# Two-layer transformer kernel: attention 1 forms its turned input, q, k and row stacking one iteration earlier, behind the routing

## The chip, the cores and the metric

The kernel runs on one core of one Trainium2 chip. The metric is device time in microseconds (us), the lower the better. One launch computes the whole batch of 32 sequences.

## The reference

Per sequence (256 tokens of width 128) two layers are computed, each an attention and a feed-forward part, each behind a layer norm and with a residual:

```python
x = L0_attn_x                                   # (32, 256, 128)
x = x + _L0_attn_ref(_layernorm(x), W_qkv, b_qkv, W_proj, b_proj)      # 16 heads of 8, causal softmax
x = x + _L0_ffn_ref(_layernorm(x), Wg, Wu, Wd, Wr, temperature)        # 8 experts, all computed, weighed by the routing
x = x + _L1_attn_ref(_layernorm(x), Wq, Wk, Wv, Wo, slopes, power)     # s/(|s|+1), then ((s+1)/2)**power, ALiBi, causal
x = x + _L1_ffn_ref(_layernorm(x), w_gate, w_up, w_down)               # blockwise FP4 quantise and dequantise, SiLU gate
...
inh = jax.nn.sigmoid(x @ Wr / temperature)      # the routing of the first feed-forward part, (tokens, 8)
dist = jnp.abs(inh - GOLDEN_CENTER)
w = jnp.exp(-dist / 0.1) * in_zone              # and a fallback on the two best experts
```

The chain for one sequence is attention 0 ("a0"), experts ("f0"), attention 1 ("a1"), FP4 feed-forward ("f1").

## The kernel before, in words

The program is a software pipeline written out by hand. Every engine runs a function `body(i, par)` for i from -3 to 35; bodies 5 to 28 are a hardware loop of two bodies a turn, the others are written out. In body i, each part works on a different sequence: `nn = i + 2` has its first norm turned and its q and k of attention 0 made, `nx = i + 1` has the row maxima of attention 0 computed (`max_pair` on TensorE, `read_max` on VectorE), `a0 = i` runs attention 0 and its routing, `f0 = i - 1` the experts, `a1 = i - 2` attention 1, `t1 = i - 3` the end of attention 1 and the first half of the FP4 part, `f1 = i - 4` its second half. There is no scheduler: the order in which the calls stand in each engine's `body` is the order of its queue, and semaphores (`wait_ge`, `then_inc`) join the engines.

What the change touches:

- `turn_x(2, ...)` (two TensorE transposes of the normalised input of attention 1, line 462), `copy_xT(2, ...)` (ScalarE, line 891), `make_qk("a1", ...)` (TensorE, lines 470 to 472), `copy_qk("a1", ...)` (ScalarE, line 900), `rest` and `split` (VectorE, lines 1183, 1191, 1194), which cut q and k into three bf16 parts, and `keep_parts` and `stack` (SP, lines 357, 373, 374): two DMAs to DRAM and twelve back into the stacked operands QS and KS.
- The small PSUM bank `MB` (tile `mm_b`). It holds, one after the other, the turned x of three norms, q and k of attention 1, both v, both normalised outputs and projections, the routing logits, the turned hidden of the FP4 part and its result. Each user waits until the one before it has been read.
- `route` (TensorE, line 628), `route_exp` (ScalarE, line 946), `route_dist` and `route_weights` (VectorE), which make the expert weights of sequence a0.
- Attention 1 per pair of heads p: `scores1` (TensorE, lines 540, 543), `a1_abs` and `a1_rcp` (ScalarE: absolute value, logarithm, exponential, lines 916, 922, 924), `g_pair` (VectorE, line 1240), `square` (ScalarE, line 929), a mask on GpSimd, `values("a1", ...)`. `scores1` of pair p waits for `g_pair` of pair p - 2.
- `keep_streaming` and `stream_early` (lines 615, 622): groups of three bf16 matmuls whose results nobody reads. 24 and 5 of them stand in each body, before and after the change.
- `place_rows` on SP (line 348): 28 DMAs that write constant rows into the stacked operands, once, in body -2. They wait for three rows that ScalarE spreads (`spread_slopes`, line 881).

Of the kernel before, what the change touches and what calls it, by code (L numbers as in the profile page):

```python
# [70 lines left out]
def build(nc, B, x, wq0, wk0, wv0, bq0, bk0, bv0, wo0, bo0, wg, wu, wd, wr, temp,  # L71
          wq1, wk1, wv1, wo1, slopes, power, fg, fu, fd, out):
    ctx = ExitStack()
    with ctx:
# [235 lines left out]
        def _(sp):  # L310
# [88 lines left out]
            def body(i, par):  # L399
                nn, nx, a0, a1, f1 = i + 2, i + 1, i, i - 2, i - 4  # L400
# [23 lines left out]
        def _(pe):  # L424
# [20 lines left out]
            def turn_x(i, n, bank):  # L445
# [8 lines left out]
                elif i == 2:  # L454
                    pe.wait_ge(f1_y, count(n - 3))
# [18 lines left out]
            def make_v(a, n, par):  # L474
# [197 lines left out]
            def f1_turn(n, t):  # L672
                if t == 0:
# [3 lines left out]
                    pe.wait_ge(s_eneg, count(n + 4))  # L677
# [14 lines left out]
            def body(i, par):  # L692
# [4 lines left out]
                if active(f1):  # L697
                    f1_up(f1)
                if active(a1):
                    turn_x(2, a1, MB)  # L700
                if active(t1):
                    values("a1", t1, 2)
                if active(a0):
                    scores0(a0, par, 0)
                if active(a1):
                    make_qk("a1", a1, par)
                if active(nn):
                    turn_x(0, nn, MA)
                if active(f0):
                    ups(f0, 0)  # L710
                if active(t1):
                    values("a1", t1, 3)
                if active(f0):
                    ups(f0, 1)
                if active(t1):
                    turn_out("a1", t1)
                if active(a1):
                    make_v("a1", a1, par)
                if active(a0):
                    scores0(a0, par, 1)  # L720
                if active(nn):
                    make_qk("a0", nn, par)
                if active(f0):
                    ups(f0, 2)
                if active(a0):
                    scores0(a0, par, 2)
                if isinstance(i, int) and i == -2:
                    turn_fp4_weights()
                if active(f0):
                    ups(f0, 3)  # L730
                if active(a0):
                    scores0(a0, par, 3)
                if active(t1):
                    turn_normalised("a1", t1)
                if active(a0):
                    values("a0", a0, 0)
                if active(t1):
                    project("a1", t1)
                if active(a0):
                    scores0(a0, par, 4)  # L740
                    values("a0", a0, 1)
                if active(nx):
                    max_pair(nx, odd, 0)
                if active(a0):
                    scores0(a0, par, 5)
                if active(f0):
                    downs(f0, 0)
                    downs(f0, 1)
                if active(nx):
                    max_pair(nx, odd, 1)  # L750
# [10 lines left out]
                if active(a0):  # L761
                    values("a0", a0, 2)
                    values("a0", a0, 3)
                if active(t1):
                    stream_early(t1, 3)
                if active(a1):
                    scores1(a1, par, 1)
                if active(t1):
                    stream_early(t1, 3)
                if active(nx):  # L770
                    max_pair(nx, odd, 2)
                if active(t1):
                    stream_early(t1, 3)
                if active(a0):
                    turn_out("a0", a0)
                if active(t1):
                    stream_early(t1, 3)
                if active(a1):
                    scores1(a1, par, 2)
                if active(t1):  # L780
                    stream_early(t1, 3)
                if active(a0):
                    turn_normalised("a0", a0)
                    keep_streaming(a0, 3)
                    project("a0", a0)
                    keep_streaming(a0, 3)
                if active(a1):
                    scores1(a1, par, 3)
                if active(a0):
                    keep_streaming(a0, 3)  # L790
                if active(nx):
                    max_pair(nx, odd, 3)
# [6 lines left out]
                if active(a1):  # L799
                    scores1(a1, par, 4)  # L800
                if active(a0):
                    keep_streaming(a0, 3)
                if active(nx):
                    max_pair(nx, odd, 4)
                if active(a0):
                    keep_streaming(a0, 3)
                if active(t1):
                    turn_x(3, t1, MB)
                if active(a0):
# [3 lines left out]
                if active(a0):  # L813
                    keep_streaming(a0, 3)
                if active(a1):
                    scores1(a1, par, 5)
                if active(a0):
                    keep_streaming(a0, 3)
                if active(nx):
                    max_pair(nx, odd, 6)  # L820
                if active(a0):
                    keep_streaming(a0, 3)
                if active(a1):
                    values("a1", a1, 0)
                if active(a0):
                    keep_streaming(a0, 3)
                    turn_x(1, a0, MB)
                    keep_streaming(a0, 3)
                if active(nx):
                    max_pair(nx, odd, 7)  # L830
                if active(a0):
                    keep_streaming(a0, 3)
                    route(a0)
                    keep_streaming(a0, 3)
                if active(a1):
                    scores1(a1, par, 6)
                if active(a0):
                    keep_streaming(a0, 3)
                if active(a1):
                    scores1(a1, par, 7)  # L840
                if active(a0):
# [840 lines left out]
```

## Time and profile before

| | |
|---|---|
| median of 3 runs | 1881.56 us (1881.1 to 1886.54) |
| the profiled execution | 1880.81 us, span 1879.1 us |
| TensorE matmul busy | 1653.4 us (88% of the span) |
| VectorE busy | 1403.6 us (75%) |
| ScalarE busy | 1390.7 us (74%) |
| GpSimd busy | 810.1 us (43%) |
| mean granted TensorE clock | 0.972 of 2.4 GHz |

The span runs from the first to the last instruction. Busy shares are means over start, steady bodies and end, and TensorE's share holds the matmuls of `keep_streaming` and `stream_early`. In the profile of before, line numbers are those of the program before; in the changed program the lines of ScalarE's and TensorE's functions lie one to seven lines away.

### The profile page before, as it was taken

To read this page: it belongs to the slowest core of one execution; us is meant where nothing else is said; L and a number is where in the kernel's file an instruction comes from. 1 tells how busy PE (TensorE), PEld (TensorE's weight loads), DVE (VectorE), ACT (ScalarE), POOL (GpSimd) and SP (SyncE) were. 2 spreads that over 40 slices of the span, in tenths; PEclk is the share of its full clock that TensorE was granted. 3 is DMA by queue.
4 is the path that set the end of the run, shared out by engine and by line. 5 is a ranking of instruction groups with operands and counts; after the bars stand their busy time and mean duration, and the time that the engine had idled before them with its cause. 6 is when DMAs were issued, how large, how long until landed. Compare 5 with 4: busy or idle time off the path is not lost. (4 is left out here: it accounts for less than half of the span.)

```text
span 1879.1 us, 47933 instructions
## 1 busy us (share of the span) xinstructions
PE 1653.4 (88%) x16621; PEld 1135.0 (60%) x16621; DVE 1403.6 (75%) x3592; ACT 1390.7 (74%) x2061; POOL 810.1 (43%) x1029
## 2 busy tenths in 40 slices
PE   1488999999999999999999999999999999998644
PEld 0266666666666666666666666666666666666323
DVE  6355677887887878887888878877888878776544
ACT  3236777888877777888877778888877778888662
POOL 3133345444445445445444445445454454344321
PEclk9999999999999999999999999999999999999766
DMA  3122212222122222222222222221222222210100
GB/s 92 34 74 84 78 62 68 72 68 70 62 80 80 76 67 71 70 66 63 72 80 80 72 70 72 67 69 57 78 80 80 69 71 69 65 44 27 51 29 9
DMA packets 106686, 124.36 MB, mean 66 GB/s; under 512 B 20420, under 2 KB 89700, under 8 KB 102408
## 3 DMA queue, kind: packets, MB, share of 16 engines
q1 hardware_dynamic: 106504, 121.62, 20.7%
q8 instruction: 152, 2.49, 0.5%
q14 instruction: 30, 0.25, 0.0%
HBM read 90.79 MB, written 29.62 MB: 64 GB/s over the span
## 5 line engine op out<-in xcount | busy, mean ns | idle before, releaser
L615 PE MATMUL ot<-identb 128*128 128x256 bf16 x2304 | 376.8, 275 | 0.0
L909 ACT ACTIVATE work<-sc 128x768 f32<-128x768 f32 x256 | 208.1, 813 | 211.6 <-PE sc L543 211.6
L1240 DVE SCALAR_TENSOR_TENSOR work<-sc,work 128x768 f32<-128x768 f32 x256 | 244.3, 956 | 129.6 <-ACT work L924 88.7
L1583 POOL TENSOR_TENSOR work<-work,wts_all 128x512 f32<-128x512 f32 x128 | 219.7, 1736 | 196.3 <-DVE work L1332 190.4
L1209 DVE TENSOR_REDUCE mx<-max_scores 128x6 f32<-128x768 f32 x256 | 244.0, 953 | 78.9 <-PE max_scores L511 78.9
L1561 POOL TENSOR_SCALAR_AFFINE_SELECT work<-work 128x512 f32<-128x512 f32 x256 | 163.2, 643 | 239.5 <-ACT work L929 239.2
L916 ACT ACTIVATE work<-sc,mhalf 128x768 f32<-128x768 f32 x256 | 227.9, 890 | 44.7 <-PE sc L543 43.1
L615 PEld LDWEIGHTS ot<-identb 128*128 128x128 bf16 x2304 | 194.0, 99 | 90.1 <-issue 66.1
L581 PE MATMUL ot<-work,V_a 128*32 128x256 f32 (+1 forms) x4096 | 216.6, 335 | 26.9 <-POOL work L1561 26.3
L924 ACT ACTIVATE work<-work 128x768 f32<-128x768 f32 x256 | 215.9, 843 | 8.2
L922 ACT ACTIVATE work<-work 128x768 f32<-128x768 f32 x256 | 215.7, 843 | 3.1
L929 ACT ACTIVATE work<-work 128x768 f32<-128x768 f32 x256 | 213.6, 836 | 0.3 <-DVE work L1240 0.3
L581 PEld LDWEIGHTS ot<-work,V_a 128*32 128x32 f32 x4096 | 112.1, 110 | 118.3 <-issue 71.1
L540 PE MATMUL sc<-QS_a,KS_a 64*128 64x256 bf16 x1024 | 144.7, 279 | 39.4 <-DVE work L1240 23.3
L1547 POOL TENSOR_TENSOR xb<-x_in,bo 128x256 f32<-128x256 f32 x32 | 25.9, 808 | 284.3 <-DVE x_a L1267 284.3
L1531 POOL TENSOR_SCALAR veps<-mv 128x2 f32<-128x2 f32 x128 | 46.2, 361 | 235.7 <-DVE mv L1171 227.8
L656 PE MATMUL sc<-Wd,work 128*128 128x128 f32 x1024 | 139.3, 284 | 0.7 <-DVE work L1332 0.7
L646 PE MATMUL sc<-xT,Wu 128*128 128x256 f32 x512 | 137.9, 392 | 0.7 <-DVE work L1332 0.6
L1538 POOL TENSOR_SCALAR xh<-x_a,mv,rstd 128x128 f32<-128x128 f32 x128 | 127.0, 998 | 15.8 <-POOL rstd L1533 15.8
L656 PEld LDWEIGHTS sc<-Wd,work 128*128 128x128 f32 x1024 | 121.4, 191 | 15.5 <-issue 14.6
L636 PE MATMUL sc<-xT,Wg 128*128 128x256 f32 x512 | 121.4, 380 | 3.1 <-DVE work L1240 3.0
L543 PE MATMUL sc<-QS_a,KS_a 64*128 64x128 bf16 x1024 | 114.5, 220 | 0.0
(197 smaller groups left out, 3615.8 us busy)
## 6 DMA issues: line engine op xcount, KB each, us to landing
wts_all<-wts_dram SPq DMA_DIRECT2D x32, 1024.0 KB, 4.9
parts_a<-qkp_a SPq DMA_DIRECT2D x128, 192.0 KB, 2.1
QS_a<-parts_a SPq DMA_DIRECT2D x128, 96.0 KB
KS_a<-parts_a SPq DMA_DIRECT2D x128, 96.0 KB
QS_a<-parts_a SPq DMA_DIRECT2D x128, 64.0 KB
KS_a<-parts_a SPq DMA_DIRECT2D x128, 64.0 KB
x_in<-in_x SPq DMA_DIRECT2D x32, 128.0 KB, 2.2
QS_a<-parts_a SPq DMA_DIRECT2D x128, 32.0 KB
```

The costliest lines, as they stand in the source:

```text
L581: last = mm(o[:, 0:cols], V[a][:, t, h, :], src, start=g % 2 == 0 and t == 0, stop=g % 2 == 1 and t == 1, tile_position=(0, c), skip_group ...
L615: mm(OT[:, T:2 * T], identb[:], identb[:, None, :].to_broadcast([P, 2, P]), start=False, stop=True, skip_group_check=True)
L656: last = mm(SC[0][:, t, 0:D], hg[:, e, t * P:(t + 1) * P], Wd[:, e, :], start=e == 0, stop=e == E - 1)
L909: A(PT["a0"][p % RING0][:], SC[1][:, :, 0:BLK], ACT.Exp, scale=DH ** -0.5).then_inc(at["a0", "p_exp"], 1)
L916: A(r, SC[(p + 1) % 2][:, :, 0:BLK], ACT.Abs, bias=mhalf[:, 0:1]).then_inc(s_abs, 1)
L922: A(r, r, ACT.Ln, bias=1.0).then_inc(s_log, 1)
L924: A(r, r, ACT.Exp, scale=-1.0).then_inc(s_rcp, 1)
L929: A(z, z, ACT.Square).then_inc(s_gg, 1)
L1209: V_.tensor_reduce(mx3[:, 2 * p:2 * p + 2, :], MX[:, :, 0:BLK].rearrange("p j (b k) -> p j b k", k=P), AX.X, ALU.max).then_inc(s_max_read, 1)
L1240: V_.scalar_tensor_tensor(PT["a1"][p % RING1][:], SC[(p + 1) % 2][:, :, 0:BLK], 0.5, rcp[p % RRING][:], ALU.max, ALU.mult).then_inc(s_g, 1)
L1561: return G.affine_select(out=z, in_=z, compare_op=ALU.is_ge, fill=fill, base=0, pattern=[[0, 2], [0, 2], [1, P]], channel_multiplier=-1)
L1583: G.tensor_tensor(z, z, wts_all[:, :, 2 * u:2 * u + 2].rearrange("p t e -> p e t"), ALU.mult).then_inc(s_weighed, 1)
```

## The change

The changed program computes the same. It does these things:

- Turning x of attention 1, its q and k, their three parts and the stacking move from the start of body i (sequence i - 2) to the end of the body before (sequence i - 1, "f0"), behind `route`. `make_v("a1")` stays in body i.
- The waits of the users of bank `mm_b` follow that order: `turn_x(2)` waits for `route_exp` of the same body, the first `f1_turn` for `rest("a1")`, and `make_v("a1")` for `f1_residual`.
- At the start of a body both `ups` come before the first scores, and ScalarE takes both `silu_gates` and two squares in one piece.
- The order of many other calls of TensorE, ScalarE, VectorE and GpSimd within a body is another one: the maxima of pair 1 move behind the first scores of attention 1, the filler groups stand in other places (their number is the same), `residual`, `g_pair` and the steps of the FP4 quantising are dealt out differently.
- SP: `keep_parts` and `stack` of a1 stand behind `spread_weights` instead of at the start of the body. `place_rows` stands first in body -2 instead of last.

```diff
@@ SP body
-                if active(a1):
-                    keep_parts("a1", a1)
-                    stack("a1", a1, par)
+                if isinstance(i, int) and i == -2:
+                    place_rows()
                 if active(nn):
                     keep_parts("a0", nn)
                     stack("a0", nn, par)
...
                 if active(a0):
                     spread_weights(a0)
+                if active(f0):
+                    keep_parts("a1", f0)
+                    stack("a1", f0, odd)
                 if active(f1):
                     store(f1)
-                if isinstance(i, int) and i == -2:
-                    place_rows()
@@ TensorE, waits
                 elif i == 2:
-                    pe.wait_ge(f1_y, count(n - 3))
+                    pe.wait_ge(xT_ready[3], count(n - 2))
                     pe.wait_ge(s_eneg, count(n + 1))
...
                     pe.wait_ge(at["a1", "rest_ready"], count(n))
+                    pe.wait_ge(f1_y, count(n - 3))
...
                     pe.wait_ge(xT_ready[3], count(n + 1))
-                    pe.wait_ge(s_eneg, count(n + 4))
+                    pe.wait_ge(at["a1", "rest_ready"], count(n + 3))
@@ TensorE body, near the routing
+                if active(a1):
+                    scores1(a1, par, 6)
+                if active(a0):
                     route(a0)
-                    keep_streaming(a0, 3)
-                if active(a1):
-                    scores1(a1, par, 6)
-                if active(a0):
-                    keep_streaming(a0, 3)
+                if active(f0):
+                    turn_x(2, f0, MB)
+                if active(a0):
+                    keep_streaming(a0, 3)
+                if active(f0):
+                    make_qk("a1", f0, odd)
                 if active(a1):
                     scores1(a1, par, 7)
@@ VectorE body, end
                 if active(nx):
-                    read_max(nx, 7)
                     max_parts(nx)
+                if active(f0):
+                    rest("a1", f0)
                 if active(a0):
                     route_dist(a0)
+                if active(f0):
+                    split("a1", f0, 1)
+                if active(a0):
                     route_weights(a0, 0)
+                if active(f0):
+                    split("a1", f0, 2)
```

Three places, as the engines' queues have them (names end in the number of the buffer; mm_b, max_scores, sc0 and sc1 are PSUM banks).

The first place is the routing in a steady body. ScalarE before, from the copy of the turned x of the experts (xT1) on; eneg is `route_exp`, `L929` a square, `L916` the absolute value of pair 6, `L960` and `L961` the copies of the turned hidden:

```order
L891 COPY xT1<-mm_b 128x256
L929 ACTIVATE work<-work 128x768
L946 ACTIVATE eneg<-mm_b,ntinv 128x16
L929 ACTIVATE work<-work 128x768
L914 REGISTER_ALU
L916 ACTIVATE work<-sc1,mhalf 128x768
L959 REGISTER_ALU
L960 COPY hqT<-mm_b 128x256
L961 COPY hqT<-mm_b 96x128
```

ScalarE at the same place in the changed program:

```order
L886 COPY xT1<-mm_b 128x256
L941 ACTIVATE eneg<-mm_b,ntinv 128x16
L886 COPY xT2<-mm_b 128x256
L909 REGISTER_ALU
L911 ACTIVATE work<-sc1,mhalf 128x768
L924 ACTIVATE work<-work 128x768
L890 REGISTER_ALU
L895 CAST qkp_a1<-mm_b 128x512
L924 ACTIVATE work<-work 128x768
```

The two squares that stood between the three small instructions now stand behind them, and two copies of attention 1 (xT2, qkp_a1) are new here.

The second place is the start of a steady body on TensorE, before the change, from `f1_up` on; `L462` with xh2 is `turn_x(2)`, `L470` to `L472` is `make_qk("a1")`, `L537` to `L543` the first scores of attention 0:

```order
L669 MATMUL max_scores<-WguT,xT3 128x352 x2
L462 MATMUL mm_b<-ident,xh2 128x128 x2
L581 MATMUL ot<-work,V_a1 32x256 x4
L581 MATMUL ot<-work,V_a1 32x128 x4
L549 ISA
L553 REGISTER_ALU
L537 MATMUL sc1<-causalT_x,identb_x 128x256
L537 MATMUL sc1<-causalT,identb 128x256
L537 MATMUL sc1<-causalT,identb 128x2x64
L537 MATMUL sc1<-causalT_x,identb_x 128x2x64
L540 MATMUL sc1<-QS_a0_0,KS_a0_0 128x256 x2
L543 MATMUL sc1<-QS_a0_0,KS_a0_0 128x128 x2
```

TensorE at the same place in the changed program (line 647 is `ups`):

```order
L670 MATMUL max_scores<-WguT,xT3 128x352 x2
L643 ISA
L647 MATMUL sc0<-xT1,Wu 128x256 x4
L550 ISA
L554 REGISTER_ALU
L538 MATMUL sc1<-causalT_x,identb_x 128x256
L538 MATMUL sc1<-causalT,identb 128x256
L538 MATMUL sc1<-causalT,identb 128x2x64
L538 MATMUL sc1<-causalT_x,identb_x 128x2x64
L541 MATMUL sc1<-QS_a0_1,KS_a0_1 128x256 x2
L544 MATMUL sc1<-QS_a0_1,KS_a0_1 128x128 x2
```

Turned x, q and k of attention 1 are gone from it, and two `ups` stand ahead of the first scores, where turned x and the values of attention 1 stood.

The third place is SP in body -2. Before, behind the load of x of the second sequence:

```order
L317 DMA x_in<-in_x 128x2x128
L357 DMA parts_a0<-qkp_a0 128x3x256 x2
L373 DMA QS_a0_0<-parts_a0 24x1x2048
L374 DMA KS_a0_0<-parts_a0 24x1x2048
L373 DMA QS_a0_0<-parts_a0 16x1x2048
```

SP at the same place in the changed program:

```order
L317 DMA x_in<-in_x 128x2x128
L348 DMA KS_a0_0<-ones3 3x2048
L348 DMA QS_a1_0<-work 3x1x2048
L348 DMA KS_a1_0<-work 3x1x2048
L348 DMA QS_a1_0<-ones3 1x16x128
```

The 28 DMAs of `place_rows` are now queued ahead of the stacking of attention 0 of the first sequence.

## Rows read from the trace of the kernel before

**Rows 1.** The page: its first line, and one DMA issue (KB each, us to landing).

```profile
span 1879.1 us, 47933 instructions
...
parts_a<-qkp_a SPq DMA_DIRECT2D x128, 192.0 KB, 2.1
```

**Rows 2.** Busy us (x instructions) of each engine in one steady body, clock, DMA.

```profile
900.00:953.30 53.30, 50.55 (x523) 34.86 (x521) 42.83 (x111) 42.61 (x64) 25.08 (x32) 1.00 0.23 71
```

**Rows 3.** ScalarE timeline of a steady body: start us, us, instruction, [idle before <-releaser].

```profile
911.41 0.90 ACT L916 ACTIVATE work<-sc,mhalf 128x768 f32<-128x768 f32 x1 [0.62 <-PE sc L543]
...
929.47 0.35 ACT L891 COPY xT<-mm_b 128x256 f32<-128x256 f32 x1
...
930.54 0.27 ACT L946 ACTIVATE eneg<-mm_b,ntinv 128x16 f32<-128x16 f32 x1
...
931.45 0.89 ACT L916 ACTIVATE work<-sc,mhalf 128x768 f32<-128x768 f32 x1
...
937.96 0.84 ACT L924 ACTIVATE work<-work 128x768 f32<-128x768 f32 x1
...
947.38 0.59 ACT L900 CAST qkp_a<-mm_b 128x512 bf16<-128x512 f32 x1
...
949.45 0.82 ACT L909 ACTIVATE work<-sc 128x768 f32<-128x768 f32 x1
...
964.70 0.90 ACT L916 ACTIVATE work<-sc,mhalf 128x768 f32<-128x768 f32 x1 [0.63 <-PE sc L543]
```

**Rows 4.** TensorE timeline of the same body, same columns.

```profile
922.22 0.28 PE L505 MATMUL max_scores<-causal,identb 64*128 64x256 bf16 x1
...
922.65 0.50 PE L615 MATMUL ot<-identb 128*128 128x256 bf16 x3
...
930.00 0.51 PE L628 MATMUL mm_b<-Wr,xT 128*128 128x8 f32 x4
...
941.34 1.99 PE L636 MATMUL sc<-xT,Wg 128*128 128x256 f32 x8
...
944.35 0.38 PE L462 MATMUL mm_b<-ident,xh 128*128 128x128 f32 x2
...
944.66 0.86 PE L581 MATMUL ot<-work,V_a 128*32 128x256 f32 x16
...
945.88 0.49 PE L470 MATMUL mm_b<-xT,wq_sb 128*128 128x128 f32 x2
...
946.86 0.38 PE L462 MATMUL max_scores<-ident,xh 128*128 128x128 f32 x2
```

**Rows 5.** Groups by line, ten steady bodies: busy us, mean ns, idle before.

```profile
L1240 DVE SCALAR_TENSOR_TENSOR work<-sc,work 128x768 f32<-128x768 f32 x81 | 77.4, 956 | 30.0 <-ACT work L924 14.9 <-PE ot L581 13.8
...
L1209 DVE TENSOR_REDUCE mx<-max_scores 128x6 f32<-128x768 f32 x80 | 76.2, 953 | 19.1 <-PE max_scores L511 19.1
```

**Rows 6.** Timeline of the start: ScalarE, SP and TensorE.

```profile
26.17 10.60 ACT L881 COPY work<-slope_b 1x4096 bf16<-1x4096 bf16 x3
...
31.84 0.92 SPq L357 DMA_DIRECT2D parts_a<-qkp_a  x2
...
42.40 0.76 SPq L348 DMA_DIRECT2D KS_a<-ones  x1
...
62.17 0.73 SPq L348 DMA_DIRECT2D KS_a<-work  x1
...
54.56 0.39 PE L505 MATMUL max_scores<-causal,identb 64*128 64x256 bf16 x1 [1.84 <-DVE qkr_a L1180]
...
77.19 0.39 PE L537 MATMUL sc<-causalT_x,identb_x 64*128 64x256 bf16 x1 [5.59 <-DMA QS_a<-mT]
```

**Rows 7.** Timeline of the end, body 33: TensorE and VectorE.

```profile
1806.70 0.40 PE L540 MATMUL sc<-QS_a,KS_a 64*128 64x256 bf16 x2 [8.55 <-DMA KS_a<-parts_a]
...
1803.67 0.42 DVE L1065 TENSOR_REDUCE qmax<-xh 128x16 f32<-128x256 f32 x1 [2.42 <-POOL xh L1538]
...
1809.92 0.96 DVE L1240 SCALAR_TENSOR_TENSOR work<-sc,work 128x768 f32<-128x768 f32 x1 [4.67 <-ACT work L924]
```

More of the change, by code:

```diff
@@ L739, in body @@
                 if active(a0):
+                    values("a0", a0, 1)
+                if isinstance(i, int) and i == -2:
+                    turn_fp4_weights()
+                if active(a0):
                     scores0(a0, par, 4)
-                    values("a0", a0, 1)
+                if active(f0):
+                    downs(f0, 0)
+                if active(a0):
+                    scores0(a0, par, 5)
                 if active(nx):
                     max_pair(nx, odd, 0)
-                if active(a0):
-                    scores0(a0, par, 5)
                 if active(f0):
-                    downs(f0, 0)
                     downs(f0, 1)
-                if active(nx):
-                    max_pair(nx, odd, 1)
                 if active(a0):
@@ L774, in body @@
                 if active(a0):
-                    turn_out("a0", a0)
+                    values("a0", a0, 2)
+                if active(a1):
+                    scores1(a1, par, 1)
+                if active(a0):
+                    values("a0", a0, 3)
+                if active(nx):
+                    max_pair(nx, odd, 1)
                 if active(t1):
                     stream_early(t1, 3)
+                    stream_early(t1, 3)
+                if active(a0):
+                    turn_out("a0", a0)
+                if active(nx):
+                    max_pair(nx, odd, 2)
                 if active(a1):
@@ L790, in body @@
                     keep_streaming(a0, 3)
+                    project("a0", a0)
+                if active(a1):
+                    scores1(a1, par, 4)
+                if active(a0):
+                    keep_streaming(a0, 3)
+                    keep_streaming(a0, 3)
+                    keep_streaming(a0, 3)
                 if active(nx):
-                    max_pair(nx, odd, 3)
+                    max_pair(nx, odd, 4)
                 if active(a0):
@@ L991, in body @@
                     exp_pair(a0, 3)
+                if active(nn):
+                    copy_qk("a0", nn)
+                if active(a0):
                     exp_pair(a0, 4)
+                if isinstance(i, int) and i == -2:
+                    spread_slopes()
+                if active(a0):
                     exp_pair(a0, 5)
@@ L1048, in body @@
                 if active(a1):
-                    square(a1, 6)
+                    square(a1, 5)
             run_bodies(act, body)
@@ L1379, in body @@
                     f1_quant_h(f1, 1)
+                if active(f0):
+                    hidden(f0, 0)
+                if active(f1):
                     f1_quant_h(f1, 2)
@@ L1449, in body @@
                 if active(t1):
-                    f1_quant_x(t1, 8)
+                    f1_quant_x(t1, 6)
+                if active(nx):
+                    read_max(nx, 3)
+                if active(a1):
+                    g_pair(a1, 2)
                 if active(a0):
@@ L1619, in body @@
                     prob_pair(a1, 0, square)
+                if isinstance(i, int) and i == -2:
+                    clear_attention_1()
                 if active(a0):
```

214 lines of the change are left out of this document (87 added, 127 removed).

## The prediction, as it was made

> **What bounds the kernel now.** I read the page first, for the span [rows 1], then one steady body by engines, then the timelines of ScalarE and TensorE through that body, and last the start and the end.
>
> In a steady body of 53.30 us TensorE is busy 50.55, ScalarE 42.61, VectorE 42.83 and GpSimd 25.08 [rows 2]. That reads as bound by TensorE, but TensorE's share holds 29 groups of matmuls that only fill its time, so I ask which wait ends last in which part. Two absolute values of pair 0 (line 916), at 911.41 and 964.70, are one body apart: 53.29 us [rows 3]. The last exponential of attention 1 ends at 937.96 + 0.84 = 938.80. I call that moment T, and cut the body there.
>
> - The tail, from the absolute value of pair 0 to T, takes 27.39 us. ScalarE works through it almost without a gap, three passes and a square per pair of heads; the small copies (xT1 at 929.47, route_exp at 930.54) stand among the squares, so that their round trips over TensorE cost it nothing. The tail is ScalarE's.
> - The head, from T to the next absolute value of pair 0, takes 964.70 - 938.80 = 25.90 us. Nearly all of ScalarE's 53.30 - 42.61 = 10.7 us of idle time falls here. TensorE issues one real matmul after the other from 941.34 on (second half of the gates), with no filler group between. The head is TensorE's.
>
> So a body is a ScalarE tail plus a TensorE head. Work taken out of TensorE's head comes back in full, and time in which ScalarE stands still in the tail is paid in full.
>
> **The head.** The change takes out of it turn_x(2), 944.35 to 944.66, 0.31 us; make_qk of attention 1, 945.88 to 946.86, 0.98; and one max_pair, 922.22 to 922.65, 0.43 [rows 4]. That is 1.72 us. The first exponential of attention 0, now at 949.45, has to be free to follow: in front of it ScalarE loses the copy of x and the cast of q and k (0.59, at 947.38 [rows 3]) and gains one square, so it can be about 2 us earlier, and the cover is just enough. Both ups now come early and wait for the second silu of the gates, which needs the gates that start at 941.34; f1_up stands between and hides that wait but for some 0.1 us. The gates come about 0.6 us earlier, as the filler groups around them are gone; the second copy of turned hidden, now later in ScalarE's order, gives half of it back. New switches between downs and scores cost about 0.2. I take 1.85 us gained, between 1.3 and 2.3.
>
> **The tail.** Here the moved work lands. The two copies of attention 1 add 0.26 (my reading of a copy's slot; the copy itself lasts 0.35 [rows 3]) and about 0.5, and one square of about 0.75 leaves, so ScalarE's work is unchanged. What is new is the order copy xT1, route_exp, copy xT2 with nothing between them. Each needs TensorE to answer the one before. The first round trip: xT1 ends at 929.82, route runs 0.51 from 930.00 [rows 4], and route_exp starts at 930.54, so 0.72 us, until now under a square. The second: turn_x(2) may overwrite bank mm_b only after route_exp, and takes 0.38 [rows 4]; with the hand-overs on either side of it and less the overlap of ScalarE's small instructions that is 0.57 us. Together 1.29 us of standing still. A gap of about 0.25 us that ScalarE had before a copy of turned hidden goes, since that copy now stands behind more work. I take 1.05 us lost, with 0.5 and 2.5 as bounds: 0.5 if route comes so early that only turn_x(2) shows, 2.5 if route itself is late.
>
> What could make it late is VectorE, at 0.956 us for a g_pair and 0.953 for a read_max [rows 5], 16 of them a body. Where max_pair waits for a read_max, the filler groups and scores queued behind it on TensorE wait too. I followed the new order through with these durations: max_pair 2 waits about 0.9 us for read_max 1, scores of pair 4 about 0.8 for g_pair 2, but TensorE had been waiting before as well, and it reaches route within 0.1 us of xT1.
>
> The Trainium skill (TensorE: Matmul & The Clock Gate, on the architectural detail of the array and its queues) says that ScalarE and VectorE take their queues strictly in order. By that rule nothing behind route_exp can fill its gap. The trace agrees: each instruction of the timeline of ScalarE starts in the program's order.
>
> **Stacking and weights.** SP now issues the a1 stacking behind the expert weights. Fourteen such DMAs took 42.40 - 31.84 = 10.56 us at the start [rows 6], and one lands after 2.1 us [rows 1]. Even if they began only at 947.38, 8.6 us after T, the rows would be there at T + 21.2. Scores of attention 1 start at about T + 24. It costs nothing; if that cover were gone, each us of lateness would be one of the body's.
>
> **One body** then takes 53.29 - 1.85 + 1.05 = 52.5 us, 0.8 less. Bodies 2 to 31, thirty of them, hold attention 0 and attention 1 together: -24 us.
>
> **The start.** place_rows now stands ahead of the stacking of sequence 0, and waits for three copies on ScalarE that end at 26.17 + 10.60 = 36.77 [rows 6]. Its 28 DMAs take 42.40 to 62.90, 20.5 us, so they end at 57.3; the stacking adds 10.56 and about 2 to land: 70. The maxima of sequence 0, which started at 54.56, wait for it: 15.5 us later. Behind them SP's queue is no longer in the way when the maxima are to be written (scores waited 5.59 us for that DMA at 77.19), and the next x has arrived by then. I take +12 us, between 8 and 15.5.
>
> **The end.** In body 33 TensorE stands 8.55 us for the rows of attention 1 before 1806.70 [rows 7]. Those rows now exist a body earlier. VectorE's g_pair 0 at 1809.92 stands behind the quantising that starts at 1803.67, when GpSimd has the normalised x, and could run some 1.6 us after that; so 4.6 of the 8.55 come back. Body 32 has the same pattern with a smaller wait, 2 to 3 us. I take -7.
>
> **The sum** against the profiled execution's 1880.8 us: - 24 + 12 - 7 = 1862 us. The median of the runs is 0.8 us above that execution, which changes nothing.
>
> **The rivals.**
>
> - The tail costs nothing (14%). Route comes early and the round trips of ScalarE shrink to what the vanished gap gives back. For it: TensorE has slack in the tail. Against it: mm_b has one user at a time, and both trips are serial by their waits. Then 1.85 us a body: 1880.8 - 55 + 12 - 7 = 1831.
> - No net change (15%). TensorE is the bound after all: 50.55 of 53.30 [rows 2], none of it removed. For it: the same number of filler groups stands in every body. Against it: 2.75 us a body are still free. If its waits only change places, a body stays within 0.3 us of 53.29 and the start and end cancel: 1876 to 1886, say 1881. The Trainium skill (Perfetto Trace Analysis, identifying performance opportunities) holds that improving a kernel means improving its most contended engine; by that rule this change, which takes nothing off TensorE, would give the 1881 of this rival.
> - Slower (25%): the queue for bank mm_b near the routing. One mechanism: route now stands behind the scores of pair 6, these wait for g_pair 4, that stands behind read_max 6, and this waits for max_pair 6, which TensorE reaches only after its regrouped fillers. ScalarE, with route_exp at the head of its queue, waits for all of it, and pays turn_x(2) on top. Each us that route is later than xT1's copy is a us of the body. The loss overtakes the head's gain when the standing still passes 1.85 + 0.25 = 2.1 us, 0.8 more than I count; two such VectorE operations (1.9 us [rows 5]) in the way bring it to 3.2, 1.1 us a body more than before: 1880.8 + 33 + 5 = 1919. With one in the way, it is 1890.
> - The forecast, or within 15 us of it: 46%.
>
> **Range and chances.** 1832 to 1900 leaves out the far halves of the first and third rivals, about 2 in 10. The likeliest case alone reaches from 1847 to 1876. 0.3% (5.6 us) is what a measurement of this kernel can tell from no change. Faster by more: the forecast and the first rival, 0.60. Within it: 0.15. Slower: 0.25.
>
> **What the profile of after would show.** A steady body of 52.5 us; T to the absolute value of pair 0 in 24.0 us and the tail in 28.4; on ScalarE idle time of about 0.7 before route_exp, released by TensorE's route, and 0.6 before the copy of xT2; first maxima at about 70 us and first scores near 89; no wait for KS rows in body 33. The prediction is wrong if g_pair or read_max, not route's own length, stands behind the wait of route_exp, if the rows of a1 are waited for in steady bodies, if TensorE's granted clock falls from 2.4 GHz in the tail, or if the first maxima are not late.

## The result, and the profile after

The changed kernel takes 1902.83 us (median of 4 runs, 1901.68 to 1907.05) against 1881.4 us of the kernel before in the same runs: a ratio of 1.0111, with a 95% interval from 1.0088 to 1.0135. The forecast was 1862. The profiled execution has a span of 1900.5 us, 21.4 more than [rows 1].

One steady body of after by engines (busy us, with counts; the same columns as [rows 2]):

```profile
931.40:984.80 53.40, 50.48 (x521) 35.75 (x520) 43.19 (x111) 42.68 (x64) 23.57 (x31) 1.00 0.25 71
```

TensorE has 50.48 us of work in it, as [rows 2] had, at a granted clock of 1.00, so it is neither the work nor the clock that changed. ScalarE's timeline of the same body, which answers to [rows 3]:

```profile
931.44 0.90 ACT L911 ACTIVATE work<-sc,mhalf 128x768 f32<-128x768 f32 x1 [0.63 <-PE sc L544]
...
949.64 0.35 ACT L886 COPY xT<-mm_b 128x256 f32<-128x256 f32 x1
950.70 0.27 ACT L941 ACTIVATE eneg<-mm_b,ntinv 128x16 f32<-128x16 f32 x1 [0.70 <-PE mm_b L629]
951.56 0.37 ACT L886 COPY xT<-mm_b 128x256 f32<-128x256 f32 x1 [0.59 <-PE mm_b L462]
...
959.16 0.84 ACT L919 ACTIVATE work<-work 128x768 f32<-128x768 f32 x1
...
967.77 0.81 ACT L904 ACTIVATE work<-sc 128x768 f32<-128x768 f32 x1
...
984.82 0.90 ACT L911 ACTIVATE work<-sc,mhalf 128x768 f32<-128x768 f32 x1 [0.63 <-PE sc L544]
```

T, the end of the last exponential of attention 1, is 959.16 + 0.84 = 960.00. The **tail** from the absolute value of pair 0 takes 28.56 us, and the two waits that were forecast are there, 0.70 before route_exp and 0.59 before the copy of xT2. The **head** takes 984.82 - 960.00 = 24.82.

I read both parts in every body of both traces. Before, in the 23 bodies of the middle, the tail is 27.39 or 27.40 and the head 25.50: a body is 52.89. The body in [rows 3] is one of five whose head was 0.3 to 0.6 longer (with them the mean head is 25.59), so my 53.29 was 0.4 too much. After, the tail is 28.56 and the head 24.61 to 25.08, on average 24.71: a body is 53.27. The first absolute value of body 2 comes at 186.75 instead of 171.32 (+15.4). From there to the first absolute value of body 31 lie 29 bodies; they add 9.3 us, where I had forecast 24 off over thirty. The thirtieth holds the first of the two waits that I had put into the end, so I count it there: from the first absolute value of body 31 on, 3.3 us come back. 15.4 + 9.3 - 3.3 = 21.4, the whole difference of the spans.

Why is the head 0.8 us shorter and not 1.85? Three timelines of the head of that body, of VectorE, GpSimd and TensorE:

```profile
967.34 0.69 DVE L1328 TENSOR_TENSOR work<-sc,work 128x512 f32<-128x512 f32 x1
...
969.55 0.53 DVE L1071 TENSOR_SCALAR qm<-qv 128x704 int32<-128x704 int32 x1
970.11 1.87 DVE L1073 TENSOR_SCALAR qm<-qm 128x704 f32<-128x704 f32 x1
...
972.83 0.68 DVE L1328 TENSOR_TENSOR work<-sc,work 128x512 f32<-128x512 f32 x1
...
974.42 0.42 DVE L1251 TENSOR_TENSOR on_a<-ot,rden_a 128x256 f32<-128x256 f32 x1
```

```profile
970.08 1.53 POOL L1585 TENSOR_TENSOR work<-work,wts_all 128x512 f32<-128x512 f32 x1 [1.92 <-DMA wts_all<-wts_dram]
```

```profile
973.56 1.13 PE L647 MATMUL sc<-xT,Wu 128*128 128x256 f32 x4 [0.58 <-DVE work L1328]
974.91 0.44 PE L603 MATMUL mm_b<-ident,on_a 128*128 128x128 f32 x2 [0.21 <-DVE on_a L1251]
```

VectorE quantises the hidden values of feed-forward 1 in ten steps, 0 to 9. Step 5 (line 1071) takes 0.53 us, and step 6 (line 1073), as large, takes 1.87. It starts at 970.11, 0.03 us after GpSimd's first multiplication by the expert weights (line 1585, the weigh), and ends 0.37 after it. Hidden 1 (line 1328) stands behind it and TensorE's ups 3 waits for hidden 1; the turn of the normalised output waits a second time. Ten bodies grouped by line, after and then before (busy us, mean ns, idle before):

```profile
L1073 DVE TENSOR_SCALAR qm<-qm 128x704 f32<-128x704 f32 (+1 forms) x20 | 19.5, 977 | 0.3
```

```profile
L1077 DVE TENSOR_SCALAR qm<-qm 128x256 f32<-128x256 f32 (+1 forms) x20 | 8.0, 401 | 0.0
```

It is the same instruction, 401 ns on average before and 977 after. Each group mixes the wide and the narrow form in equal numbers, so the 0.57 us of difference stand for 1.15 us on each wide one. Before, hidden 0 stood behind this step, so that no weigh could have started:

```profile
1055.17 0.52 DVE L1077 TENSOR_SCALAR qm<-qm 128x704 f32<-128x704 f32 x1
...
1055.94 0.68 DVE L1332 TENSOR_TENSOR work<-sc,work 128x512 f32<-128x512 f32 x1
...
1057.14 0.68 DVE L1332 TENSOR_TENSOR work<-sc,work 128x512 f32<-128x512 f32 x1
```

```profile
1056.81 5.42 POOL L1583 TENSOR_TENSOR work<-work,wts_all 128x512 f32<-128x512 f32 x3 [6.23 <-DVE work L1332]
```

The change brings both ups forward, so hidden 0 starts at T + 7.3 (967.34) instead of T + 11.0, and the first weigh as soon as the weights land, at T + 10.1 instead of T + 11.8.

The start, which answers to [rows 6]: first SP's rows, then TensorE.

```profile
37.25 0.82 SPq L348 DMA_DIRECT2D KS_a<-ones  x1
...
57.56 0.92 SPq L357 DMA_DIRECT2D parts_a<-qkp_a  x2
```

```profile
70.73 0.37 PE L506 MATMUL max_scores<-causal,identb 64*128 64x256 bf16 x1 [18.14 <-DMA KS_a<-parts_a]
...
91.31 0.39 PE L538 MATMUL sc<-causalT_x,identb_x 64*128 64x256 bf16 x1 [3.60 <-DMA QS_a<-mT]
```

The first maxima are at 70.73, as forecast, and the first scores at 91.31 (forecast: near 89).

### The profile page after: what moved, and what is told of

Its sections match the earlier page's. It is cut to its first block and busy times, and to the rows that moved or that the text cites. A ratio compares the mean times of both kernels' runs of the same rounds, so it can differ in the third digit from the quotient of the medians.

```text
span 1900.5 us, 47989 instructions
## 1 busy us (share of the span) xinstructions
PE 1661.1 (87%) x16621; PEld 1166.2 (61%) x16621; DVE 1413.2 (74%) x3592; ACT 1392.8 (73%) x2061; POOL 769.7 (40%) x1029
## 5 line engine op out<-in xcount | busy, mean ns | idle before, releaser
L616 PE MATMUL ot<-identb 128*128 128x256 bf16 x2304 | 327.2, 275 | 1.4 <-DVE on_a L1251 1.3
L1585 POOL TENSOR_TENSOR work<-work,wts_all 128x512 f32<-128x512 f32 x128 | 211.7, 1656 | 133.5 <-DVE work L1328 67.7
L616 PEld LDWEIGHTS ot<-identb 128*128 128x128 bf16 x2304 | 203.0, 98 | 64.5 <-issue 40.0
L1533 POOL TENSOR_SCALAR veps<-mv 128x2 f32<-128x2 f32 x128 | 28.6, 223 | 493.4 <-DVE mv L1167 490.8
L657 PE MATMUL sc<-Wd,work 128*128 128x128 f32 x1024 | 149.6, 291 | 0.0
L657 PEld LDWEIGHTS sc<-Wd,work 128*128 128x128 f32 x1024 | 125.9, 194 | 19.5 <-issue 19.4
L506 PE MATMUL max_scores<-causal,identb 64*128 64x256 bf16 (+1 forms) x512 | 88.0, 251 | 51.5 <-DVE mx L1205 33.1
L647 PEld LDWEIGHTS sc<-xT,Wu 128*128 128x128 f32 x512 | 89.5, 189 | 57.1 <-DVE work L1328 24.6
```

The costliest lines, as they stand in the source:

```text
L616: mm(OT[:, T:2 * T], identb[:], identb[:, None, :].to_broadcast([P, 2, P]), start=False, stop=True, skip_group_check=True)
L647: last = mm(SC[0][:, u % 2, (e % 2) * T:(e % 2 + 1) * T], Wu[:, e, :], xT[1][:], start=True, stop=True)
L657: last = mm(SC[0][:, t, 0:D], hg[:, e, t * P:(t + 1) * P], Wd[:, e, :], start=e == 0, stop=e == E - 1)
L1585: G.tensor_tensor(z, z, wts_all[:, :, 2 * u:2 * u + 2].rearrange("p t e -> p e t"), ALU.mult).then_inc(s_weighed, 1)
```

## The experiments

Reruns of the kernel before beside each group gave medians of 1883.7 to 1886.7 us; ratios are to those. Beside after it had been 1881.4, so a difference in us between after and an experiment is uncertain by 2 to 5 us: by the ratios, experiment 6 would be 36 us below after and not 31. "Head" and "tail" are read over all the bodies of each profile.

**1. The rows placed last again.** SP's order alone:

```
 def body(i, par):                      # SP
-    if i == -2: place_rows()
     ...
     if active(f1): store(f1)
+    if i == -2: place_rows()
```

> After, with one thing put back: SP places the counted rows of attention 1 behind everything else of body -2, as before. Theory (the start is SP's queue): the first absolute value of the first full body came at 186.75 us after the change and at 171.32 before, 15.4 later, because the 28 DMAs of the rows stand ahead of the stacking of sequence 0. Then that absolute value comes at 171 to 173 and the whole takes 1902.8 - 15 = 1888 (1886 to 1891). Rival (the stacking of attention 1, which also changed its place in SP's order, is what is late): then 3 to 6 us come back, 1898.

Measured: 1905.89 us, ratio 1.0113 (1.0095 to 1.0132), and the first absolute value at 191.11. Both theories are wrong: nothing came back in all. The first maxima do start earlier, at 58.76 instead of 70.73, but the gain is lost behind them. SP issues the parts of sequence 0 only at 45.93 us (31.84 in [rows 6]), and VectorE's rows say why:

```profile
45.93 0.92 SPq L357 DMA_DIRECT2D parts_a<-qkp_a  x2
```

```profile
30.87 0.67 DVE L1061 TENSOR_REDUCE qmax<-fgu 88x32 f32<-88x512 f32 x1
...
45.09 0.68 DVE L1190 TENSOR_TENSOR qkp_a<-qkr_a,qkp_a 128x512 bf16<-128x512 f32 x1
```

Its last split (line 1190) stands behind the quantising of the small weights, which fills VectorE from 30.87 to 45.1. In the changed order of VectorE `split("a0", nn, 2)` moved behind it. The diff holds this line, and I had not costed it. The maxima are written at 88.20 as in after, now behind the 28 DMAs of the rows and the stacking of the second sequence.

**2. Hidden 1 early.** VectorE's order alone:

```
-    hidden 0; steps 2..7; hidden 1; copy_v; normalise; hidden 2; step 8; hidden 3
+    hidden 0, 1; steps 2..6; copy_v; normalise; hidden 2; step 7; hidden 3; step 8
```

> After, with VectorE's order in the head changed alone: hidden 1 directly behind hidden 0, step 7 of the quantising behind hidden 2, the normalising of attention 1 ahead of step 7, step 8 behind hidden 3. Same instructions. Theory (TensorE's head waits for VectorE): ups 3 waited 0.51 to 0.58 us for hidden 1 and the turn of the normalised output 0.2 to 0.4 for VectorE, 0.96 us in a body of 53.26; without them 0.9 us a body in 30 bodies comes back, 1902.8 - 27 = 1876 (1872 to 1882), and T to the absolute value of pair 0 takes 23.8 us instead of 24.7. Rival (the head is TensorE's own work, or the waits move to a later instruction): less than 0.3 us a body, 1894 to 1903.

Measured: 1906.09 us, ratio 1.0113 (1.0089 to 1.0137). No gain, but an accident showed the cause. The head takes 23.75 us in five of the steady bodies, just what the theory said, and 24.9 to 25.1 in the others. A body of each kind, VectorE and below it GpSimd:

```profile
971.58 1.77 DVE L1071 TENSOR_SCALAR qm<-qv 128x704 int32<-128x704 int32 x1
973.38 1.73 DVE L1073 TENSOR_SCALAR qm<-qm 128x704 f32<-128x704 f32 x1
```

```profile
1025.07 0.53 DVE L1071 TENSOR_SCALAR qm<-qv 128x704 int32<-128x704 int32 x1
1025.63 1.73 DVE L1073 TENSOR_SCALAR qm<-qm 128x704 f32<-128x704 f32 x1
```

```profile
971.45 3.28 POOL L1585 TENSOR_TENSOR work<-work,wts_all 128x512 f32<-128x512 f32 x2 [1.84 <-DMA wts_all<-wts_dram]
...
1025.13 3.60 POOL L1585 TENSOR_TENSOR work<-work,wts_all 128x512 f32<-128x512 f32 x2 [1.97 <-DMA wts_all<-wts_dram]
```

In the first body step 5 starts 0.13 us after the weigh and lasts 1.77; in the second it starts 0.06 before it and lasts 0.53. Step 6 is caught by the weighs in both. So two steps are lengthened in one body and one in the other, and the turn of the normalised output waits 1.03 us for VectorE in the first.

**3. The round trips covered.** ScalarE's order alone, with the reciprocal of pair 5 split:

```
-    rcp 5; copy xT1; route_exp; copy xT2; abs 6; square 3; copy_qk; square 4
+    ln 5; copy xT1; exp 5; route_exp; square 3; copy xT2; abs 6; square 4; copy_qk
```

> After, with ScalarE's order around the routing changed alone: the copy of xT1 goes between the logarithm and the exponential of pair 5, and square 3 between route_exp and the copy of xT2, so that neither round trip over TensorE leaves ScalarE standing. Same instructions. Theory (the tail is ScalarE's): 0.70 + 0.59 us of idle time a body go, less about 0.15 that the second trip is longer than a square; 1.1 us x 30 = 33, so 1870 (1866 to 1876), and the tail takes 27.4 us instead of 28.56. Rival (TensorE, busy for 50.6 of 53.3 us, bounds the tail too): it comes back as other waits of ScalarE, at most 0.3 us a body, 1893 to 1903.

Measured: 1895.58 us, ratio 1.0054 (1.0035 to 1.0073); the tail takes 28.39. Nearer to the rival. The wait of the second trip is gone, but route comes late:

```profile
1055.31 0.50 PE L616 MATMUL ot<-identb 128*128 128x256 bf16 x3
1055.75 0.28 PE L541 MATMUL sc<-QS_a,KS_a 64*128 64x256 bf16 x2
...
1056.02 0.61 PE L629 MATMUL mm_b<-Wr,xT 128*128 128x8 f32 x4
```

```profile
1054.71 0.96 DVE L1245 SCALAR_TENSOR_TENSOR work<-sc,work 128x768 f32<-128x768 f32 x1
```

```profile
1054.98 0.37 ACT L886 COPY xT<-mm_b 128x256 f32<-128x256 f32 x1
...
1056.67 0.28 ACT L947 ACTIVATE eneg<-mm_b,ntinv 128x16 f32<-128x16 f32 x1 [0.57 <-PE mm_b L629]
```

xT1 is copied by 1055.35, yet route starts at 1056.02, behind a filler group and scores 6. The g_pair that scores 6 need ends at 1055.66, just before they start. But they start 0.44 us after the filler group, and scores 5, which also stand behind one, start 0.42 after theirs, so g_pair cost scores 6 0.02 us at most. It is TensorE's own queue, with the filler group in it, that brings route late. This is the queue near mm_b of my third rival, but its link over VectorE costs next to nothing. It had stood right behind the round trip, which hid it.

**4. The three edits together.**

> The three edits together. If each is worth what its own theory says and they add up: 1902.8 - 15 - 27 - 33 = 1828 (1822 to 1840), 0.972 of the kernel before. Rival: with both waits gone a body would be 51.2 us long, and TensorE with 50.6 us of work in it, its filler groups included, becomes the bound; then a body stays at 51.7 or more and the whole at 1842 or more.

Measured: 1902.36 us, ratio 1.0102 (1.0079 to 1.0124). Nothing adds up: the first two did nothing alone, and the 7 us of the third do not show either. It tells nothing of TensorE as a bound: seven steady heads are at 23.75, the others at 24.9 to 25.1, as in experiment 2.

**5. Both causes of the late start.** Experiment 1, and on VectorE:

```
-    read_max 0; quantise_weights; scale_weights; ...; split("a0", nn, 2)
+    read_max 0; ...; split("a0", nn, 2); quantise_weights; scale_weights
```

> After, with the rows placed last again as in the first experiment, and on VectorE the last split of the q and k of sequence 0 ahead of the quantising of the small weights of body -2, where it stood before. In the first experiment the parts of sequence 0 could be issued only at 45.93 us instead of 31.84, because that split (0.68 us) ran at 45.09 behind 14 us of quantising. Theory (two edits each delay the start by about 14 us and hide each other): now the first maxima start at 54 to 56 us, the first absolute value of body 2 comes at 171 to 174, and the whole takes 1902.8 - 14 = 1889 (1886 to 1892). Rival (the start is held by a third thing, the first x or the reordered copies of ScalarE): 1898 to 1905.

Measured: 1891.06 us, ratio 1.0028 (1.0014 to 1.0041), 12 us less than after; the first absolute value at 176.37:

```profile
176.37 0.90 ACT L911 ACTIVATE work<-sc,mhalf 128x768 f32<-128x768 f32 x1 [1.73 <-PE sc L544]
```

The theory holds for its main part: two delays of some 14 us lay side by side, and undoing one gave nothing in all. The first scores come at 77.89, against 77.19 in [rows 6]. The other 4.3 of the 5 us that are left arise in bodies 0 and 1. Which moved step makes them longer I did not separate.

**6. The weigh kept clear of the steps.** After, with this alone:

```
 VectorE
-    hidden 0; steps 2..7; hidden 1; copy_v; normalise; hidden 2; step 8; hidden 3
+    steps 2..6; hidden 0, 1; copy_v; normalise; hidden 2; step 7; hidden 3; step 8
 TensorE
-    ups 2; make_qk a0; turn_out a1; scores 2
+    make_qk a0; turn_out a1; ups 2; scores 2
```

> After, with VectorE and TensorE reordered in the head alone. VectorE: steps 2 to 6 of the quantising, then hidden 0 and 1, copy_v, the normalising, hidden 2, step 7, hidden 3, step 8. TensorE: make_qk of attention 0 and turn_out of attention 1 ahead of ups 2. In the second experiment the head took 23.75 us in 9 bodies and 25.0 in the others: where step 5 started at T + 10.15, after GpSimd's weigh had begun at 10.02, it lasted 1.77 us, where it started at 10.08, before the weigh at 10.14, 0.53. Theory (a step of VectorE that has all its operands in SBUF and starts while GpSimd multiplies runs only when that is over): with hidden 0 behind step 6 the weigh cannot start before both steps are done, both last 0.53, and the head takes 23.7 us in every body: 1902.8 - 30 = 1873 (1868 to 1880). Rival (steps 5 and 6 are slow for another reason, or the head's end is TensorE's own work in another order): heads of 24.5 or more, 1893 to 1905.

(The steady bodies with a short head in experiment 2 are five; the nine in this text are a miscount.) Measured: 1871.83 us, ratio 0.9919 (0.9894 to 0.9945), and the head takes 23.73 or 23.74 in every steady body. The step's group:

```profile
L1073 DVE TENSOR_SCALAR qm<-qm 128x256 f32<-128x256 f32 (+1 forms) x20 | 8.1, 404 | 0.3
```

404 ns on average instead of 977. The weighs now meet steps 7 and 8 instead, two tensor_tensor operations of 128x704 that read SBUF alone. Step 7 takes 1.48 us instead of 0.88 (step 8 likewise 1.62), but TensorE no longer waits for VectorE in the head:

```profile
957.58 1.48 DVE L1075 TENSOR_TENSOR qv<-qv,qm 128x704 f32<-128x704 f32 x1
```

```profile
955.31 5.14 POOL L1585 TENSOR_TENSOR work<-work,wts_all 128x512 f32<-128x512 f32 x3 [2.87 <-DVE work L1328]
```

So a lengthened step costs only where somebody waits for what stands behind it. This one reordering, with no instruction added or taken away, makes the changed kernel faster than the kernel before.

**7. Route first.** Experiment 3, and:

```
 TensorE
-    scores1 6; route; turn_x2; filler; make_qk; scores1 7; filler x2; turn_max
+    route; scores1 6; turn_x2; filler; make_qk; scores1 7; turn_max; filler x2
 ScalarE
-    copy_max; abs 7
+    abs 7; copy_max
```

> The third experiment with the queue on TensorE shortened as well: route ahead of scores 6 of attention 1, turn_max ahead of two filler groups, and ScalarE's copy of mT behind the absolute value of pair 7. In the third experiment the tail fell only from 28.56 to 28.39 us: route ran at 18.50 us after the absolute value of pair 0 although xT1 was there at 17.83, since scores 6 at 18.23 waited for g_pair 4 (17.19 + 0.95), and the copy of mT then waited 0.48 us for turn_max. Theory (the tail is ScalarE's once route is not behind VectorE): the tail takes 27.4 us, the whole 1902.8 - 1.15 x 30 = 1868 (1865 to 1875). Rival (TensorE and VectorE have no slack left in the tail): it stays above 28.0 and the whole above 1887.

(For scores 6 and g_pair 4 see experiment 3: it was TensorE's own queue that brought them late.) Measured: 1891.29 us, ratio 1.0029 (1.0014 to 1.0043), the tail 28.11 and 28.27 in turn. Both trips are covered, and a third wait is in their place; this row is of the next kernel, whose tail is the same:

```profile
1028.84 0.38 ACT L961 COPY hqT<-mm_b 128x256 f32<-128x256 f32 x1 [0.88 <-PE mm_b L682]
```

The copy of turned hidden waits for a turn that stands on TensorE behind 12 filler matmuls.

**8. Experiments 5, 6 and 7 together.**

> The three of this group together. If they add up: 1902.8 - 14 - 30 - 35 = 1824 (1818 to 1835), 0.97 of the kernel before, with bodies of 23.7 + 27.4 = 51.1 us. Rival: TensorE, 50.6 us busy in a body with its filler groups, becomes the bound, or its granted clock falls; then bodies of 51.8 or more and 1845 or more.

Measured: 1846.68 us, ratio 0.979 (0.9763 to 0.9818); bodies of 51.85 and 52.01 in turn, that is 23.74 + 28.11 or 28.27. The parts add up: 11.8 + 31.0 + 11.5 = 54.3, and 1902.8 - 54.3 = 1848.5. The difference to 1824 is what experiment 7 did not bring. A body of 51.9 does not by itself speak for TensorE as the bound, since ScalarE's wait stands in it.

**9. The turn early.** Experiment 8, and:

```
 TensorE
-    turn_max; filler x4; f1_turn 0; filler x2; f1_turn 1
+    turn_max; filler; f1_turn 0; filler x5; f1_turn 1
 ScalarE
-    copy of hidden 0; ln 6; exp 6
+    ln 6; copy of hidden 0; exp 6
```

> The kernel that holds all three edits of the last group, with its last wait in the tail taken out: there ScalarE stood 0.88 us before the first copy of turned hidden, for a turn that stands on TensorE behind four filler groups (22.02 to 23.34 us after the absolute value of pair 0) and for the rest of q and k of attention 1. Now the turn stands behind one filler group, and the logarithm of pair 6 goes ahead of the copy. Theory (the tail is ScalarE's once its three round trips are covered): the tail falls from 28.2 to 27.4 us, the whole from 1846.7 to 1823 (1819 to 1830), 0.967 of the kernel before. Rival (TensorE bounds a body near 51.9): 1843 or more.

Measured: 1860.05 us, ratio 0.9866 (0.9845 to 0.9887), 13 slower than experiment 8. The tail fell to 27.70, but the head rose to 24.61: more was given back than gained. ScalarE ends the tail at 1009.54 + 27.70 = 1037.24, and TensorE starts the gates 1.19 us later:

```profile
1032.72 1.80 PE L616 MATMUL ot<-identb 128*128 128x256 bf16 x15
1034.36 0.49 PE L682 MATMUL mm_b<-ident,hq 128*128 128x128 f32 x3
...
1038.43 1.89 PE L637 MATMUL sc<-xT,Wg 128*128 128x256 f32 x8
```

The head begins where TensorE's queue is done with the tail, not at T. The rival is right that TensorE is the bound in this stretch, though the 15 filler matmuls from 1032.72 on are most of its work there.

**10. The multiplication cut.** After, in its own order; 248 of 256 columns of GpSimd's multiplication are left out:

```
-    z = hg[:, 2 * u:2 * u + 2, :]
+    z = hg[:, 2 * u:2 * u + 2, 0:8]
```

> After, unchanged in order, but GpSimd multiplies only the first 8 of 256 columns of each hidden pair by the expert weights; the rest of that multiplication is left out. Theory (GpSimd's weigh, not the order as such, makes VectorE late): step 6 of the quantising, 1.79 us while the first weigh runs, lasts 0.53 at the same place in the same order; hidden 1 ends at about T + 12.1 and ups 3 does not wait; the head takes 23.8 us in every body instead of 24.7, the whole 1902.8 - 28 = 1875 (1870 to 1882). Rival (step 6 is slow by itself at this place): nothing changes, 1900 to 1905.

Measured: 1874.03 us, ratio 0.9941 (0.9919 to 0.9962), 29 less than after; the head takes 23.73 to 23.75 in every steady body. The group, in the unchanged order of after:

```profile
L1073 DVE TENSOR_SCALAR qm<-qm 128x256 f32<-128x256 f32 (+1 forms) x20 | 8.2, 408 | 0.3
```

**11. The same cut in the kernel before.**

> The kernel before, with the same cut of GpSimd's multiplication as the run above. Theory (before, the three multiplications ran back to back from T + 11.8 under operations of VectorE that read PSUM, and TensorE never waited for hidden 1): almost nothing is gained, heads stay at 25.4 to 25.5 us and the whole within 5 us of 1881 to 1887, although GpSimd is rid of 5 to 6 us of work in a body. Rival (the multiplication costs its share in either kernel): 25 us or more come off, 1858.

Measured: 1885.55 us, ratio 1.0005 (0.9993 to 1.0018); heads of 25.50. The same 5 us of GpSimd's work a body are worth nothing before and 29 us in all after.

**12. Fillers out.** Experiment 9 without 5 of its filler groups:

```
-    f1_turn 0; filler x5; f1_turn 1; values 1; filler; f1_gate
+    f1_turn 0; filler;    f1_turn 1; values 1;         f1_gate
```

> The kernel of the ninth experiment with 5 of the 8 filler groups between turn_max and the gate of feed-forward 1 taken out (15 matmuls that only fill TensorE's time). In the ninth the tail fell to 27.70 us, but the gates started only 1.19 us after its end instead of 0.40, because 15 filler matmuls from 23.18 to 24.82 stood ahead of the second turn of hidden; the head grew from 23.74 to 24.61. Theory (the head starts where TensorE's queue ends the tail, and its fillers are now part of the path): the head goes back to 23.8 us, the body to 51.4, the whole to 1860 - 27 = 1833 (1828 to 1842). Rival (fewer columns let TensorE's granted clock fall from 2.4 GHz to 1.2 in part of the body): more than 1855, with a granted clock below 0.95.

(Seven filler groups stand between turn_max and the gate, not the eight of this text; two are left.) Measured: 1839.65 us, ratio 0.9769 (0.9752 to 0.9785), the lowest of all, 63 us less than the changed kernel and 2.3% less than the kernel before (the interval overlaps that of experiment 8). One steady body:

```profile
1047.50:1099.05 51.55, 48.52 (x506) 34.34 (x505) 43.12 (x112) 42.58 (x64) 23.71 (x31) 1.00 0.25 73
```

The body is 51.52 as expected (51.4), split otherwise (tail 27.15, head 24.37), and the granted clock is 1.00 with 48.52 us of TensorE's work. At this place the fillers gave nothing and cost 0.8 us a body.

## Why the prediction was wrong

**The head: this is the step that failed.** "I take 1.85 us gained": it was 0.8 (25.50 to 24.71). The work that I counted out of it did leave: from start to start of the groups on TensorE, turn_x(2), make_qk and a max_pair held 0.31 + 0.99 + 0.34 = 1.64 of my 1.72 us, and the split groups of downs cost 0.19, as said. What I left out, a term that my sum put at nothing, is that TensorE now waits for VectorE: 0.58 us at ups 3 and 0.21 at the turn behind it by the rows, and 0.96 a body by what experiment 10 gives back. I checked the cover on ScalarE ("the cover is just enough") and not on VectorE and GpSimd, where hidden 0 comes 3.6 us earlier and the first weigh 1.7. Experiment 10 takes the cause away in the order as it stands (24.71 to 23.74); experiment 6 removes the overlap by order and gives back the same; experiment 11 shows that the kernel before paid nothing for it. Of the 40 us between forecast and result, the bodies between start and end hold 33: 9.3 + 24.

Without VectorE's waits a body is 23.74 + 28.56 = 52.30 (experiment 6), 0.6 less than 52.89, where I had said 0.8. Over 30 bodies the missing 0.96 us is 29 of the 33. Another 0.12 a body is what I lost too little in the tail and 0.1 what I gained too much in the head, 6.6 us in all, and some 2 us go off again, as the kernel before had five heads of 0.3 to 0.6 us more.

**The tail: right.** Forecast +1.05, measured 28.56 - 27.39 = 1.17; 0.70 and 0.59 us of standing still against 0.72 and 0.57. The released instructions are those named. "It reaches route within 0.1 us of xT1" was true, and experiment 3 shows how thin that was: with xT1 0.7 us earlier, route came 0.1 us earlier.

**Stacking and weights: right in sum, with a side that I missed.** Rows of attention 1 are not waited for in a steady body. But the weights now land at T + 10, and that moment decides which step of VectorE the weigh meets.

**The start: +12 forecast, +15.4 measured.** First maxima at 70.73 against my 70, which is 16.2 late. The term that was mis-sized is what comes behind: I gave 3.5 us back for the shorter wait on SP's queue. At the first scores 2.1 were back (91.31 against 77.19, 14.1 late), and bodies 0 and 1 lost 1.3 of it again. The mechanism was incomplete too: VectorE's split alone would have made the start late (experiments 1 and 5).

**The end: -7 forecast, -3.3 measured** from body 31 on. Between the first absolute values of bodies 32 and 33 7.5 us came back, and the 8.55 us of [rows 7] are gone. From the latter to the end, which I had not costed, 3.0 us were lost, and no run separates why. Before body 32 nothing came back, because there too TensorE waits for hidden:

```profile
1774.93 1.13 PE L647 MATMUL sc<-xT,Wu 128*128 128x256 f32 x4 [2.87 <-DVE work L1328]
```

Its wait of 4.13 us for the rows of attention 1 before body 32's first scores is gone, and 2.87 us stand before ups 3 in its place.

**The rivals.** "Slower" had the right sign and, with one operation in the way (1890), came nearest in time, but it had the wrong place: the two VectorE operations in the way were not in the queue for mm_b near the routing but in the head, one operation lengthened by 1.3 us. "No net change" (1876 to 1886) was not the mechanism either: 1.6 us of TensorE's work did leave the head, and waits for VectorE of 0.96 us came into its place, much as that rival's last condition names it. The Trainium skill (Perfetto Trace Analysis, identifying performance opportunities) advises in general to improve the most contended engine. I had read that as a rule on this engine's work alone, by which nothing could be gained where none is taken off TensorE. Experiment 6 has the same 16,600 matmuls and is 31 us faster than after, because it takes away TensorE's waits, so the trace does not agree with my reading.

## What to carry to other kernels

When work leaves the engine that sets the pace of a stretch, replay the whole stretch for every engine that feeds it, the slack ones too: what now starts earlier can run beside something that it never met before. Read a length that is asserted to be the same from a row where its new neighbour runs. And when undoing one part of a change gives nothing back, look for a second delay of the same length beside it before the theory is dropped.

## What the runs showed of the hardware

Some instructions of VectorE that read SBUF alone hardly run beside GpSimd's 128x512 multiplication. Steps 5 and 6, tensor_scalar operations of 128x704 elements, take 0.53 us alone and 1.73 to 1.87 when they start 0.03 to 0.5 us after one. Where step 5 starts 0.06 us ahead of it, it takes its 0.53 (experiment 2), and GpSimd's first two multiplications then take 3.60 us instead of 3.28. Steps 7 and 8, tensor_tensor operations with both inputs in SBUF, grow from 0.88 to 1.48 and 1.62 (experiment 6). Others are not touched: a reciprocal of 128x32 takes 0.35 us with and without a multiplication beside it, and hidden (line 1332 before, 1328 after), one of whose two inputs is in PSUM, keeps its 0.68 us, as the row at 1057.14 shows. The Trainium skill (SBUF — State Buffer, who interferes with whom) states this as an exclusive lock on a port pair that VectorE and GpSimd share: the first to start holds it for its whole instruction, tensor_scalar can be one that wants it, and an instruction with at most one input in SBUF, outside the two-port modes, is not. By that rule the order of the two starts decides, and the trace agrees: 1.77 us for step 5 with its start 0.13 us behind the multiplication's, 0.53 us with it 0.06 us ahead.
